# Pairing the row-maximum matmuls of an attention kernel on the two halves of TensorE's rows

## The chip, the cores and the metric

The kernel runs on one core of a Trainium2 chip. The metric is the device time of one execution in microseconds; the time before is 5090.72 us, the median of three runs (5082.02 to 5095.88). TensorE is called PE here, VectorE DVE, ScalarE ACT, GpSimd POOL and SyncE SP.

## The reference

The kernel computes a transformer block on 4096 tokens of width 256: attention of 16 heads (16 wide) over all tokens with a relative-position bias, a layer norm, two layers of windowed attention with a gated feed-forward part, and another layer norm. The change lies in the first attention:

```
qh, kh, vh = split(q @ in_proj_weight.T + in_proj_bias)      # 16 heads of width 16
scores = einsum('bhid,bhjd->bhij', qh / sqrt(d), kh)
rel    = clip(pos[None, :] - pos[:, None], -64, 64) + 64
bias   = take_along_axis(einsum('bhid,rd->bhir', qh, rel_pe), rel)
attn   = softmax(scores + bias, axis=-1)
out    = einsum('bhij,bhjd->bhid', attn, vh)
```

The softmax needs the maximum of each query's row over all 4096 keys before the exponentials.

## The kernel before

`project_heads` makes queries, keys and values of all heads and stores queries and keys in HBM, each cut into three bf16 parts (high, middle, low) so that sums of bf16 products keep the precision of f32. A product q k is then a sum of six products of parts, which stand below one another on 96 rows of PE (`Q_PARTS` and `K_RUNS` say which part stands on which 16 rows; `ROWS` is 96).

`attend` works in chunks of 512 queries of one head: 16 heads x 8 chunks = 128 chunks, in a loop of two chunks a pass. A chunk has two kinds of score matmuls. The *maxima* (`max_group`) put 128 queries on the columns of PE and stream 512 keys; DVE reduces each result of 128 x 512 to one maximum per query (`bank_max`). A chunk has 32 of them, and they run ahead: in slots 0 to 15 of a chunk stand the last sixteen of the next chunk, in slots 16 to 31 the first sixteen of the one after. Where queries and keys are near, one or two further matmuls of 128 columns (`near_window` times an identity) add the bias. The *scores* (`score`) have the keys on the columns and the queries streaming; the row maximum, negated, enters them through two further rows (98 in all). ACT takes the exponential of two key tiles at a time (`exp_pair`, 16 a chunk, numbered 0 to 15), DVE adds the near bias to pairs 2, 3, 4, 5 and 10 before (`near_add`), and PE multiplies the result with the values (`pv_quad`): four key tiles side by side on four strips of 32 columns of PE, in f32. This is a group of weighted values.

PE's order is written out in `chunk`: eight turns, each of one `pv_quad`, four maxima and four scores of the tiles two turns later. In turns 0 and 1 a block of 16 small matmuls (`make_bias`) makes a piece of the near bias of a chunk nine chunks on, which ACT copies out of PSUM after exponentials 5 and 7 (`keep_bias`); this stops nine chunks before the end. In turn 5 the found maxima are turned to rows (`max_to_rows`), and at the end of turn 7 `sum_quadrants` turns the finished chunk's output.

The maxima share three PSUM banks (`shared_ps`) with these. `SHARED_USES` lists all uses of a chunk in order, and use i takes bank i modulo 3; `bank_free` makes PE wait until the use three places earlier has been read, by DVE for a maximum, by ACT for a bias block (`bias_read`). DVE goes through the slots in order, with the near additions of pair 4 ahead of slot 2, of pair 5 ahead of slot 3, of pair 10 ahead of slot 14, and of pairs 2 and 3 of the next chunk ahead of slots 30 and 31.

SP loads keys in four pieces (three transfers each), queries twice (for scores and for maxima, six transfers each) and values for the chunk after next.

Of the kernel before, what the change touches and what calls it, by code (L numbers as in the profile page):

```python
# [22 lines left out]
P = 128  # L23
# [11 lines left out]
CH = 512  # L35
# [4 lines left out]
Q_PARTS = (0, 0, 0, 1, 1, 2)  # L40
K_RUNS = (3, 2, 1)
# [3 lines left out]
MROWS = 2  # L45
VW = D + 1
# [265 lines left out]
def attend(nc, q_parts, k_parts, v_wide, ident, w_out_T, b_out, ident_f, out_weights, out_bias, v_bias, b_in,  # L312
# [12 lines left out]
    SLOT_SCORES = ((0, 1), (2, 3), (), ())  # L325
# [10 lines left out]
    CLEARED = 12  # L336
# [8 lines left out]
    with ExitStack() as ctx:  # L345
# [4 lines left out]
        max_queries = [sb(f"max_queries{i}", [ROWS, CH], BF16) for i in range(2)]  # L350
# [23 lines left out]
        SHARED_USES = (max_uses[:4] + [("bias", 0)] + max_uses[4:8] + [("bias", 1)]  # L374
                       + max_uses[8:ROWS_SLOT] + [("rows", 0)] + max_uses[ROWS_SLOT:] + [("sum", 0)])
# [41 lines left out]
        def load_max_queries(eng, n, par):  # L417
            h, c = place(n)
            for t, which in enumerate(Q_PARTS):
                eng.dma_start(max_queries[par][t * D:(t + 1) * D, :],  # L420
                             q_parts[bass.ds(h, 1), which * D:(which + 1) * D, bass.ds(c * CH, CH)]
                             ).then_inc(max_queries_in[par], 16)

        @block.sync
        def _(sp):
            sp.dma_start(ident_f[:], ident).then_inc(consts_in, 16)

            def load_keys(n, par, j):
# [3 lines left out]
                for run in K_RUNS:  # L432
# [4 lines left out]
                    row += rows  # L437

# [46 lines left out]
        def _(pool):  # L485
# [15 lines left out]
            pool.memset(one_b[:], 1.0).then_inc(cleared, 1)  # L501
            pool.wait_ge(cleared, CLEARED)

# [51 lines left out]
        def _(pe):  # L555
# [16 lines left out]
            def max_group(n, par, k, bank, first=False):  # L572

                t, g = k % TPC, k // TPC
                if k == 0:
                    pe.wait_ge(window_ready, n + 1)
                if k == 0 or first and k == TPC:
                    pe.wait_ge(max_queries_in[par], (n // 2) * QUERY_DMAS + QUERY_DMAS)
                if first and k == TPC:
                    pe.wait_ge(keys_in[par][0], 48)  # L580
                if t == 0:
                    last_tile = TPC * g + 2 * TPC - 2
                    for j, (a, b, _) in enumerate(PIECES):
                        if a <= last_tile < b or (g == 0 and j == 0):
                            pe.wait_ge(keys_in[par][j], (n // 2) * 48 + 48)
                near = {0: [(0, t + 1, P), (1, t + 2, 0)],
                        TILES // TPC - 1: [(TPC - 1, t, 2 * P)]}.get(g, [])
                mm = pe.matmul(bank, max_queries[par][:, t * P:(t + 1) * P],  # L588
                               keys[par][0:ROWS, (t + TPC * g) * P:(t + TPC * (g + 1)) * P],
                               start=True, stop=not near)  # L590
                for i, (pos, slab, u) in enumerate(near):
                    mm = pe.matmul(bank[:, pos * P:(pos + 1) * P], near_window[par][:, slab, u:u + P],  # L592
                                   ident_b[:], start=False, stop=i == len(near) - 1)
                mm.then_inc(max_ready, 1)

# [8 lines left out]
            def score(n, par, c):  # L604
# [10 lines left out]
                mm = pe.matmul(out[:, 0:cut], keys[par][:, tile * P:(tile + 1) * P],  # L615
                               queries[par][:, 0:cut], start=True, stop=True)
                if cut < CH:
                    mm = pe.matmul(out[:, cut:CH], keys[par][:, (tile + TILES) * P:(tile + TILES + 1) * P],
# [34 lines left out]
            def max_slot(n, par, bias, slot, ahead):  # L653

# [4 lines left out]
                bank_free(n, bias, "max", slot)  # L659
                bank = shared("max", slot)  # L660
                if k < MAX_GROUPS:
                    max_group(n + 1, 1 - par, k, bank)
                else:
                    max_group(n + 2, par, k - MAX_GROUPS, bank)

            def chunk(n, par, bias, ahead):


                for turn in range(QUADS):
                    pv_quad(n, par, turn)  # L670
                    for i in range(4):
                        slot = 4 * turn + i
                        if slot == ROWS_SLOT and ahead:
                            if ahead == 2:
                                bank_free(n, bias, "rows", 0)
                            max_to_rows(n + 1, 1 - par)
# [1343 lines left out]
```

## Time and profile before

| what | before |
|---|---|
| runs | 5082.02 to 5095.88 us, median 5090.72 |
| profiled execution, its span | 5090.4 us, 115530 instructions |
| PE busy | 4873.3 us (96%) |
| DVE busy | 4096.8 us (80%) |
| ACT busy | 3113.8 us (61%) |
| POOL busy | 1024.1 us (20%) |
| DMA | 243.96 MB, 48 GB/s |

The page gives one time for the profiled execution, its span. Weight loads have a row of their own (PEld) and lie beside the matmuls. A matmul's record is longer than the distance to the next one, since matmuls are pipelined, so a busy PE is not PE at its peak and distances between starts say more than durations. DVE's instructions overlap by a little in the same way.

### The profile page before, as it was taken

To read this page: it belongs to the slowest core of one execution; us is meant where nothing else is said; L and a number is where in the kernel's file an instruction comes from. 1 tells how busy PE (TensorE), PEld (TensorE's weight loads), DVE (VectorE), ACT (ScalarE), POOL (GpSimd) and SP (SyncE) were. 2 spreads that over 40 slices of the span, in tenths; PEclk is the share of its full clock that TensorE was granted. 3 is DMA by queue.
4 is the path that set the end of the run, shared out by engine and by line. 5 is a ranking of instruction groups with operands and counts; after the bars stand their busy time and mean duration, and the time that the engine had idled before them with its cause. 6 is when DMAs were issued, how large, how long until landed. Compare 5 with 4: busy or idle time off the path is not lost. (4 is left out here: it accounts for less than half of the span.)

```text
span 5090.4 us, 115530 instructions
## 1 busy us (share of the span) xinstructions
PE 4873.3 (96%) x33636; PEld 2498.8 (49%) x33636; DVE 4096.8 (80%) x8742; ACT 3113.8 (61%) x4636; POOL 1024.1 (20%) x828
## 2 busy tenths in 40 slices
PE   7799999999999999999999999999899989899899
PEld 4333333333333333333333333333688867688776
DVE  7588888888888888888888888897688844688755
ACT  5366666666666666666666666666666722566621
POOL 3311111111111111111111111110433310233210
PEclk8699999999999999999999999999899999999999
DMA  6422212122222221221212211122300000000000
GB/s 197 87 51 59 57 51 56 50 57 59 52 55 55 53 56 51 59 56 51 56 50 57 59 51 51 50 54 62 109 1 0 13 6 0 19 0 0 21 25 21
DMA packets 255914, 243.96 MB, mean 48 GB/s; under 512 B 86413, under 2 KB 199249, under 8 KB 253905
## 3 DMA queue, kind: packets, MB, share of 16 engines
q1 hardware_dynamic: 244592, 214.83, 16.1%
q0 software_dynamic: 8976, 26.77, 2.6%
q10 hardware_dynamic: 2256, 1.21, 0.1%
q8 instruction: 51, 0.84, 0.1%
q14 instruction: 39, 0.31, 0.0%
HBM read 210.72 MB, written 31.72 MB: 48 GB/s over the span
## 5 line engine op out<-in xcount | busy, mean ns | idle before, releaser
L840 DVE TENSOR_REDUCE group_max<-shared_ps 128x1 f32<-128x512 f32 x4048 | 2672.0, 686 | 388.7 <-PE shared_ps L588 316.6
L755 ACT ACTIVATE probs<-scores 128x1024 f32<-128x1024 f32 x2048 | 1986.8, 1022 | 985.5 <-DVE scores L815 707.1
L588 PE MATMUL shared_ps<-keys,max_queries 96*128 96x512 bf16 x4052 | 1406.8, 382 | 1.9 <-DVE group_max L840 1.0
L615 PE MATMUL scores<-queries,keys 98*128 98x512 bf16 (+3 forms) x4096 | 1224.5, 370 | 4.6 <-ACT probs L755 2.9
L630 PE MATMUL out_ps<-probs,values 128*17 128x512 f32 x8192 | 1078.9, 598 | 5.3 <-ACT probs L755 0.6
L588 PEld LDWEIGHTS shared_ps<-keys,max_queries 96*128 96x128 bf16 x4052 | 389.0, 96 | 1095.6 <-DVE group_max L840 599.4
L309 POOL TENSOR_TENSOR near_window<-near_bias,one_f 128x1536 bf16<-128x1536 f32 x128 | 351.6, 2747 | 2736.3 <-DVE max_parts L834 2127.8
L615 PEld LDWEIGHTS scores<-queries,keys 98*128 98x128 bf16 x4096 | 366.1, 98 | 304.6 <-ACT probs L755 60.6
L1608 ACT ACTIVATE sim_prob<-sim_prob,shift,norm 128x256 f32<-128x256 f32 x512 | 300.6, 591 | 23.7 <-DVE shift L1810 22.8
L641 PEld LDWEIGHTS shared_ps<-block_q,block_table 96*128 96x128 bf16 x4096 | 235.5, 114 | 106.5 <-issue 66.1
L641 PE MATMUL shared_ps<-block_q,block_table 96*128 96x32 bf16 x4096 | 274.6, 233 | 0.2
L815 DVE TENSOR_TENSOR scores<-scores,near_bias 128x192 f32<-128x192 f32 (+2 forms) x768 | 245.2, 334 | 32.2 <-PE scores L615 17.2
L630 PEld LDWEIGHTS out_ps<-probs,values 128*17 128x17 f32 x8192 | 136.1, 95 | 274.6 <-issue 232.2
L592 PE MATMUL shared_ps<-ident_b,near_window 128*128 128x128 bf16 x1524 | 252.2, 219 | 0.0
L1805 DVE CUSTOM_DVE_ANT_0 sim_prob<-quad,mask 128x256 f32<-128x256 f32 x512 | 181.8, 420 | 45.5 <-issue 45.0
L1674 ACT ACTIVATE gate<-quad,b 128x512 f32<-128x512 f32 x96 | 66.1, 689 | 236.9 <-PE quad L1529 236.9
L592 PEld LDWEIGHTS shared_ps<-ident_b,near_window 128*128 128x128 bf16 x1524 | 150.0, 98 | 121.8 <-issue 0.8
L1343 POOL TENSOR_TENSOR rot_a<-rot_a,rot_b 128x512 f32<-128x512 f32 x64 | 82.2, 1285 | 601.5 <-DVE rot_b L1736 601.5
L1587 ACT ACTIVATE squares<-bank 128x512 f32<-128x512 f32 x128 | 75.6, 591 | 202.1 <-PE bank L1403 201.8
L1541 PE MATMUL bank<-w,hidden 128*128 128x256 f32 (+1 forms) x768 | 190.5, 391 | 1.4 <-DVE hidden L1890 1.4
L1346 POOL TENSOR_TENSOR norm<-norm,layer_expo 128x16 f32<-128x16 f32 x64 | 186.4, 2912 | 11.1 <-DVE norm L1746 8.7
L746 ACT ACTIVATE near_bias<-shared_ps 128x512 f32 (+1 forms) x256 | 152.2, 595 | 50.3 <-PE shared_ps L641 50.3
(206 smaller groups left out, 5700.8 us busy)
## 6 DMA issues: line engine op xcount, KB each, us to landing
keys<-k_parts SPq DMA_DIRECT2D x384, 96.0 KB, 2.1
values<-v_wide SPq DMA_DIRECT2D x448, 68.0 KB, 1.9
keys<-k_parts SPq DMA_DIRECT2D x384, 64.0 KB, 2.0
keys<-k_parts SPq DMA_DIRECT2D x128, 132.0 KB, 2.4
head_q<-q_parts POOLq DMA_DIRECT2D x96, 128.0 KB, 5.3
keys<-k_parts SPq DMA_DIRECT2D x384, 32.0 KB, 1.8
queries<-q_parts SPq DMA_DIRECT2D x768, 16.0 KB, 1.7
max_queries<-q_parts SPq DMA_DIRECT2D x762, 16.0 KB, 1.6
```

Of the source, the lines that this page charges most:

```text
L309: return pool.tensor_tensor(out, in_, ones[:].to_broadcast(list(in_.shape)), ALU.mult)
L588: mm = pe.matmul(bank, max_queries[par][:, t * P:(t + 1) * P], keys[par][0:ROWS, (t + TPC * g) * P:(t + TPC * (g + 1)) * P], start=True, s ...
L592: mm = pe.matmul(bank[:, pos * P:(pos + 1) * P], near_window[par][:, slab, u:u + P], ident_b[:], start=False, stop=i == len(near) - 1)
L615: mm = pe.matmul(out[:, 0:cut], keys[par][:, tile * P:(tile + 1) * P], queries[par][:, 0:cut], start=True, stop=True)
L630: mm = pe.matmul(out_ps[32 * i:32 * i + VW, :], values[par][:, ORDER[4 * q + i], :], probs[(2 * q + i // 2) % 4][:, i % 2, :], start=q == ...
L641: mm = pe.matmul(shared("bias", half)[:, i * TILES:(i + 1) * TILES], block_table[par][:, BLOCK_U - 1 - u:BLOCK_U - 1 - u + P], block_q[par ...
L755: act.activation(probs[s % 4][:], scores[s % 2][:], ACT.Exp).then_inc(exp_done, 1)
L815: ins = dve.tensor_tensor(part, part, near_bias[:, bass.ds(h % 2, 1), bass.ds(c * TPC + slab, 1), u:u + b - a], ALU.add)
L840: dve.tensor_reduce(group_max[par][:, k:k + 1], bank, AX.X, ALU.max).then_inc(max_read, 1)
L1346: pool.tensor_tensor(norm[par][:], norm[par][:], expo[:, 0:2 * LHEADS].rearrange("p (h a) -> p h a", a=1), ALU.pow).then_inc(S.norm_ready, 1)
L1541: mm = pe.matmul(res, hidden[0:rows, i, w * P:(w + 1) * P], w2[0:rows, i, :], start=i == 0, stop=i == HT - 1)
L1608: ins = act.activation(prob[:, h, :], sim[:, h, :], ACT.Exp, bias=shift[:, head:head + 1], scale=norm[par][:, head, :], accum_out=total[:, ...
```

## The change

The 96 rows are dealt out anew, and keys and queries of the maxima get 16 more rows, behind the two that carry the row maximum in the scores (zeros stand in these for the maxima). A maximum then takes four products of parts: the even slots those on rows 0 to 63, the odd slots those on rows 64 to 113. The two halves of PE's rows hold one maximum each. The scores still take all six products.

In `chunk` the four maxima of a turn become two pairs: one behind the weighted values, before the scores, and one behind the scores and the bias block, in front of the next weighted values. Both matmuls of a pair come after the waits for both their banks. The near matmuls stand behind the pair's tiles in the first pair, ahead of them in the second. `SHARED_USES` follows the new order, so bias blocks stand two slots earlier in it. The maxima of the first two chunks, made ahead of the loop, stay single.

```diff
-Q_PARTS = (0, 0, 0, 1, 1, 2)
-K_RUNS = (3, 2, 1)
+Q_PARTS = (0, 0, 0, 1, 2, 1)
+K_RUNS = (3, 1, 2)
+EXTRA = ROWS + MROWS
+ALL_ROWS = EXTRA + D
+MAX_HALVES = (slice(0, 64), slice(64, ALL_ROWS))
+MAX_Q_ROWS = ((0, 0), (D, 0), (2 * D, 0), (3 * D, 1), (4 * D, 0), (5 * D, 0), (EXTRA, 1))
-        SHARED_USES = (max_uses[:4] + [("bias", 0)] + max_uses[4:8] + [("bias", 1)]
-                       + max_uses[8:ROWS_SLOT] + [("rows", 0)] + max_uses[ROWS_SLOT:] + [("sum", 0)])
+        SHARED_USES = (max_uses[:2] + [("bias", 0)] + max_uses[2:6] + [("bias", 1)]
+                       + max_uses[6:ROWS_SLOT] + [("rows", 0)] + max_uses[ROWS_SLOT:] + [("sum", 0)])
...
+                sp.dma_start(keys[par][EXTRA:ALL_ROWS, a * P:b * P],
+                             k_parts[bass.ds(h, 1), 0:D, bass.ds(c * CH + a * P, (b - a) * P)]
+                             ).then_inc(keys_in[par][j], 16)
...
+            for i in range(2):
+                pool.wait_ge(cleared, CLEARED - 2 + i)
+                pool.memset(max_queries[i][ROWS:EXTRA, :], 0.0).then_inc(cleared, 1)
...
+            def max_tile(par, k, bank, near_stands=False):
+                t, g = k % TPC, k // TPC
+                rows = MAX_HALVES[k % 2]
+                return pe.matmul(bank, max_queries[par][rows, t * P:(t + 1) * P],
+                                 keys[par][rows, (t + TPC * g) * P:(t + TPC * (g + 1)) * P],
+                                 start=not near_stands, stop=True, skip_group_check=True)
...
+            def max_pair(n, par, k, banks, near_first):
+                max_waits(n, par, k)
+                near = bool(near_of(k))
+                if near and near_first:
+                    for i in range(2):
+                        max_near(par, k + i, banks[i], opens=True)
+                for i in range(2):
+                    mm = max_tile(par, k + i, banks[i], near_stands=near and near_first)
+                    if not near or near_first:
+                        mm.then_inc(max_ready, 1)
+                if near and not near_first:
+                    for i in range(2):
+                        max_near(par, k + i, banks[i]).then_inc(max_ready, 1)
...
-            def max_slot(n, par, bias, slot, ahead):
+            def max_slots(n, par, bias, slot, ahead):
                 k = LEAD + slot
                 if ahead < (1 if k < MAX_GROUPS else 2):
                     return
-                bank_free(n, bias, "max", slot)
-                bank = shared("max", slot)
+                for i in range(2):
+                    bank_free(n, bias, "max", slot + i)
+                banks = (shared("max", slot), shared("max", slot + 1))
+                near_first = slot % 4 == 2
...
                 for turn in range(QUADS):
                     pv_quad(n, par, turn)
-                    for i in range(4):
-                        slot = 4 * turn + i
-                        if slot == ROWS_SLOT and ahead:
...
-                        max_slot(n, par, bias, slot, ahead)
-                        for c in SLOT_SCORES[i]:
-                            if turn < QUADS - 2:
-                                score(n, par, 4 * (turn + 2) + c)
-                            elif ahead:
-                                score(n + 1, 1 - par, 4 * (turn - QUADS + 2) + c)
+                    if 4 * turn == ROWS_SLOT and ahead:
...
+                    max_slots(n, par, bias, 4 * turn, ahead)
+                    for c in range(4):
+                        if turn < QUADS - 2:
+                            score(n, par, 4 * (turn + 2) + c)
+                        elif ahead:
+                            score(n + 1, 1 - par, 4 * (turn - QUADS + 2) + c)
                     if bias and turn < 2:
                         bank_free(n, bias, "bias", turn)
                         make_bias(n + NEXT_GEN, (par + NEXT_GEN) % 2, turn)
+                    max_slots(n, par, bias, 4 * turn + 2, ahead)
```

On PE, from the first bias block of a chunk to the place in turn 1 where the bank of that block is waited for, the order before is as follows (`shared_ps` are the three banks, the small 128x32 matmuls the bias block, those into `out_ps` the weighted values, the ISA row at L566 the wait for ACT's copy):

```order
L641 MATMUL shared_ps1<-block_q1,block_table1 128x32 x16
L630 MATMUL out_ps<-probs2,values0 17x512 x2
L630 MATMUL out_ps<-probs3,values0 17x512 x2
L564 REGISTER_ALU
L588 MATMUL shared_ps2<-keys1,max_queries1 128x512
L611 REGISTER_ALU
L615 MATMUL scores0<-queries0,keys0 128x512 x2
L564 REGISTER_ALU
L588 MATMUL shared_ps0<-keys1,max_queries1 128x512
L611 REGISTER_ALU
L615 MATMUL scores1<-queries0,keys0 128x512 x2
L566 ISA
```

Now the same stretch, where the wait for ACT's copy is the ISA row at L579, reads:

```order
L689 MATMUL shared_ps2<-block_q1,block_table1 128x32 x16
L577 ISA
L577 REGISTER_ALU
L611 MATMUL shared_ps0<-keys1,max_queries1 128x512
L611 MATMUL shared_ps1<-keys1,max_queries1 128x512
L678 MATMUL out_ps<-probs2,values0 17x512 x2
L678 MATMUL out_ps<-probs3,values0 17x512 x2
L579 ISA
L577 REGISTER_ALU
L611 MATMUL shared_ps2<-keys1,max_queries1 128x512
L611 MATMUL shared_ps0<-keys1,max_queries1 128x512
```

Before, two maxima and four scores of turn 1 stand between the weighted values and the wait for the copy; now the wait stands directly behind the weighted values, and two maxima of turn 0 have moved behind the bias block.

On PE, turn 2, whose weighted values end just before the first row, was in this order up to the next weighted values:

```order
L564 REGISTER_ALU
L588 MATMUL shared_ps<-keys,max_queries 128x512
L611 REGISTER_ALU
L615 MATMUL scores<-queries,keys 128x512 x2
L564 REGISTER_ALU
L588 MATMUL shared_ps<-keys,max_queries 128x512
L611 REGISTER_ALU
L615 MATMUL scores<-queries,keys 128x512 x2
L566 REGISTER_ALU
L588 MATMUL shared_ps<-keys,max_queries 128x512
L564 REGISTER_ALU
L588 MATMUL shared_ps<-keys,max_queries 128x512
```

After the change, turn 2 stands in this order, from its weighted values (`out_ps`) to the next:

```order
L678 MATMUL out_ps<-probs,values 17x512 x4
L579 REGISTER_ALU
L577 REGISTER_ALU
L611 MATMUL shared_ps<-keys,max_queries 128x512 x2
L659 REGISTER_ALU
L663 MATMUL scores<-queries,keys 128x512 x2
L659 REGISTER_ALU
L663 MATMUL scores<-queries,keys 128x512 x2
L577 REGISTER_ALU x2
L611 MATMUL shared_ps<-keys,max_queries 128x512 x2
L678 MATMUL out_ps<-probs,values 17x512 x4
```

The four maxima have become two pairs around the four scores, and each pair has its two waits ahead of both matmuls. DVE's and ACT's instructions keep their order.

## Rows read from the trace of the kernel before

**Rows 1.** The page's first line: span and instructions.

```profile
span 5090.4 us, 115530 instructions
```

**Rows 2.** Attention stretch: us; PE, PEld, DVE, ACT, POOL busy; PEclk, DMA share, GB/s.

```profile
1000.00:2000.00 1000.00, 998.54 (x6975) 385.45 (x6978) 875.37 (x1675) 671.94 (x761) 175.60 (x147) 1.00 0.23 55
```

**Rows 3.** The joining of a chunk's maxima (L823), first and last start.

```profile
L823 DVE TENSOR_REDUCE row_max<-group_max x103: 206/208/213, 407.4 to 3088.4; 128x4 f32<-128x32 f32 x103
```

**Rows 4.** PE in order of time: start us, us, engine, line, instruction; turn 6.

```profile
2015.95 1.05 PE L630 MATMUL out_ps<-probs,values 128*17 128x512 f32 x8
2016.94 0.39 PE L588 MATMUL shared_ps<-keys,max_queries 96*128 96x512 bf16 x1
2017.17 0.60 PE L615 MATMUL scores<-queries,keys 98*128 98x512 bf16 x2
...
2018.25 0.60 PE L588 MATMUL shared_ps<-keys,max_queries 96*128 96x512 bf16 x2
2018.78 1.05 PE L630 MATMUL out_ps<-probs,values 128*17 128x512 f32 x8
```

**Rows 5.** DVE in order of time, its maxima in turns 4 and 6.

```profile
2012.68 1.29 DVE L840 TENSOR_REDUCE group_max<-shared_ps 128x1 f32<-128x512 f32 x2
...
2017.37 2.59 DVE L840 TENSOR_REDUCE group_max<-shared_ps 128x1 f32<-128x512 f32 x4 [0.23 <-PE shared_ps L588]
```

**Rows 6.** PE in order of time, a later layer with 64-row matmuls (L1426).

```profile
3637.39 0.60 PE L1447 MATMUL bank<-ident_f,inv_wide 128*128 128x128 f32 x4
3638.51 2.06 PE L1426 MATMUL quad<-k_T,q_T 64*128 64x128 f32 x32 [0.52 <-ACT k_T L1598]
3640.49 0.50 PE L1403 MATMUL bank<-wqkv_hi,hT_a_hi 128*128 128x512 f32 x1
```

**Rows 7.** All engines in order of time, turns 0 and 1, around the bias blocks.

```profile
2000.03 0.49 DVE L815 TENSOR_TENSOR scores<-scores,near_bias 128x192 f32<-128x192 f32 x2
...
2001.60 0.59 ACT L746 ACTIVATE near_bias<-shared_ps 128x512 f32 x1
...
2002.25 0.60 PE L588 MATMUL shared_ps<-keys,max_queries 96*128 96x512 bf16 x2
...
2002.69 1.07 PE L641 MATMUL shared_ps<-block_q,block_table 96*128 96x32 bf16 x16
2003.70 1.05 PE L630 MATMUL out_ps<-probs,values 128*17 128x512 f32 x8
```

**Rows 8.** Waits from 1000 to 3700 us: us in total, times, longest.

```profile
PEld shared_ps L588 <- ACT near_bias L746: 16.8, 45, 0.4
```

**Rows 9.** PE in order of time, first maxima of turns 0 and 2.

```profile
2023.16 0.39 PE L588 MATMUL shared_ps<-keys,max_queries 96*128 96x512 bf16 x1
...
2030.88 0.39 PE L588 MATMUL shared_ps<-keys,max_queries 96*128 96x512 bf16 x1
```

**Rows 10.** All engines in order of time, turns 2 to 5.

```profile
2004.68 0.39 PE L588 MATMUL shared_ps<-keys,max_queries 96*128 96x512 bf16 x1
...
2007.51 0.39 PE L588 MATMUL shared_ps<-keys,max_queries 96*128 96x512 bf16 x1
...
2009.31 0.22 DVE L815 TENSOR_TENSOR scores<-scores,near_bias 128x64 f32<-128x64 f32 x1
...
2009.72 3.84 ACT L755 ACTIVATE probs<-scores 128x1024 f32<-128x1024 f32 x4 [2.16 <-DVE scores L815]
...
2012.91 1.05 PE L630 MATMUL out_ps<-probs,values 128*17 128x512 f32 x8
...
2014.12 0.39 PE L588 MATMUL shared_ps<-keys,max_queries 96*128 96x512 bf16 x1
```

**Rows 11.** DVE in order of time, turn 7.

```profile
2021.45 0.35 DVE L815 TENSOR_TENSOR scores<-scores,near_bias 128x192 f32<-128x192 f32 x1
...
2022.64 0.68 DVE L840 TENSOR_REDUCE group_max<-shared_ps 128x1 f32<-128x512 f32 x1
```

**Rows 12.** Key transfers of SP (L434) ahead of the loop: ns min/median/max.

```profile
L434 SPq DMA_DIRECT2D keys<-k_parts x24: 411/422/826, 148.9 to 164.0; - x24
```

More of the change, by code:

```diff
@@ L335, in attend @@
     MAX_GROUPS = TPC * (TILES // TPC)
-    CLEARED = 12
+    CLEARED = 14
     VALUE_SPANS = (((0, 8), (8, 8), (16, 8), (24, 8)), ((0, 4), (4, 8), (12, 8), (20, 8), (28, 4)))
@@ L349, in attend @@
         queries = [sb(f"queries{i}", [ROWS + MROWS, CH], BF16) for i in range(2)]
-        max_queries = [sb(f"max_queries{i}", [ROWS, CH], BF16) for i in range(2)]
+        max_queries = [sb(f"max_queries{i}", [ALL_ROWS, CH], BF16) for i in range(2)]
         values = [sb(f"values{i}", [P, TILES, VW]) for i in range(2)]
@@ L418, in load_max_queries @@
             h, c = place(n)
-            for t, which in enumerate(Q_PARTS):
-                eng.dma_start(max_queries[par][t * D:(t + 1) * D, :],
+            for row, which in MAX_Q_ROWS:
+                eng.dma_start(max_queries[par][row:row + D, :],
                              q_parts[bass.ds(h, 1), which * D:(which + 1) * D, bass.ds(c * CH, CH)]
@@ L570, in bank_free, with max_waits @@
                     pe.wait_ge(sum_read, m + 2)
-            def max_group(n, par, k, bank, first=False):
+            def max_waits(n, par, k, first=False):
                 t, g = k % TPC, k // TPC
@@ L584, in max_group, with near_of @@
                         if a <= last_tile < b or (g == 0 and j == 0):
-                            pe.wait_ge(keys_in[par][j], (n // 2) * 48 + 48)
-                near = {0: [(0, t + 1, P), (1, t + 2, 0)],
+                            pe.wait_ge(keys_in[par][j], (n // 2) * KEY_DMAS + KEY_DMAS)
+            def near_of(k):
+                t, g = k % TPC, k // TPC
+                return {0: [(0, t + 1, P), (1, t + 2, 0)],
                         TILES // TPC - 1: [(TPC - 1, t, 2 * P)]}.get(g, [])
-                mm = pe.matmul(bank, max_queries[par][:, t * P:(t + 1) * P],
-                               keys[par][0:ROWS, (t + TPC * g) * P:(t + TPC * (g + 1)) * P],
-                               start=True, stop=not near)
@@ new lines, in max_near, with max_group @@
+            def max_near(par, k, bank, opens=False):
+                mm = None
+                for i, (pos, slab, u) in enumerate(near_of(k)):
+                    mm = pe.matmul(bank[:, pos * P:(pos + 1) * P], near_window[par][:, slab, u:u + P],
+                                   ident_b[:], start=opens and i == 0, stop=True, skip_group_check=True)
+                return mm
+            def max_group(n, par, k, bank, first=False):
+                max_waits(n, par, k, first)
+                mm = max_tile(par, k, bank)
+                mm = max_near(par, k, bank) or mm
+                mm.then_inc(max_ready, 1)
```

28 lines of the change are left out of this document (15 added, 13 removed).

## The prediction

> **What bounds the kernel now.** I read the share of each engine by stage first, then PE's, VectorE's and ScalarE's instructions in order of time over one chunk, then the waits. The whole profiled span is 5090.4 us [rows 1]; the median of the runs shown is 5090.7, so sums are made against the span and carry over unchanged. In the attention stage PE works 998.5 of 1000 us and VectorE 875 [rows 2]. A chunk is marked by the one reduction that joins its maxima: 103 of them lie between 407.4 and 3088.4 us, so 26.28 us each [rows 3]. Of 128 chunks 119 also build the near-bias of a later one (two blocks of 16 small matmuls, in turns 0 and 1); the last nine do not.
>
> A chunk has eight turns. I measure a turn from the first maximum behind one group of weighted values to the first behind the next, and call them t0 to t7; maxima are numbered by slot, four a turn. A plain turn (t6) runs from 2016.94 to the same place after 2018.78, 2.82 us [rows 4]: the weighted values take 0.99 to the first maximum (2015.95 to 2016.94), eight 512-column matmuls follow 0.22 apart (two in 0.60, where one is 0.38 long), and the step from the last of them (2018.47, the second of the two that begin at 2018.25) to the next weighted values is 0.31. That is 0.09 above the spacing: a price for going from the full array to the four column strips. VectorE reads a maximum every 0.61 (two in 1.29, one being 0.68 long), so four need 2.44, and it stands 0.23 waiting for PE at the turn's start [rows 5]. A plain turn is thus bound by PE, with VectorE 0.4 us behind it.
>
> **The change part by part.** *Pairs.* The nearest rows to two 64-row matmuls on the two halves are the similarities of the later layers, which alternate halves: 32 records in 2.06 us, one 0.27 long, so 0.058 apart, where 128-row matmuls of the same width and type are 0.11 apart (four in 0.60) [rows 6]. Two therefore run in the time of one. Bound from the other side: no overlap, 0.44 a pair in place of 0.22. I take overlap. Leaving the halves costs about 0.1: the last similarity begins at 3638.51 + 2.06 - 0.27 = 3640.30 and the full-array matmul behind it at 3640.49, 0.19 where 0.11 would do [rows 6]. I take 0.10 for a passage between half and full array, between nothing and 0.16 (what a 512-column record of 0.38 outlasts its spacing by [rows 4]).
>
> The Trainium skill (TensorEngine Tiling (Array Packing), Key Properties) says that changing the tiling mode drains the TensorE. It speaks against this change, which doubles the passages per turn from two to four; the rows agree that there is a price, of 0.08 to 0.10, and a full drain would lie near the upper bound.
>
> *A plain turn* loses two streams of 0.22 and gains two passages of 0.10: 2.82 - 0.23 = 2.59. VectorE needs 2.44, so PE still bounds it. The three shared banks do not hold it up: the pair in front needs the first slot of the pair behind read, 0.43 (matmul start to VectorE, 2016.94 to 2017.37 [rows 4, 5]) + 0.68 + 0.06 = 1.17 after the pair, and PE arrives at 0.32 + 0.88 + 0.10 = 1.30.
>
> *t0 is where the change costs.* The first bias block now stands ahead of slots 2 and 3 and takes the third bank; the next user of that bank is slot 4, in the first pair of t1. Before, slots 4 and 5 came between, and the wait for ScalarE to copy the block out cost 16.8 us in all over some 100 chunks [rows 8]. Counting from the first pair: passage and stream 0.32, four score matmuls 0.88, bias block 1.01 with its passage (2002.69 to 2003.70 [rows 7]), so the pair of slots 2 and 3 starts at 2.21. VectorE takes slot 2 at 2.64 and, being in order, only then (0.61 on, 3.25) adds the near-bias to score pair 5, which before did not wait for a bias block. From that addition to the matmul that ScalarE's copy releases the trace shows 2000.03 to 2002.25, 2.22 us: addition, exponential, copy, and 0.06 to PE [rows 7]. So slot 4 starts at 5.47. PE alone would be there at 2.21 + 0.31 + 0.99 = 3.51: it stands 1.96 us. Queued behind it are score pairs 6 and 7, the second bias block and the next weighted values; ScalarE and VectorE run dry with it.
>
> *t1.* PE needs 3.51 by the same sum. Slot 8 takes the bank of the second bias block: score pair 6 is ready at 0.32 + 0.22 + 0.38 = 0.92, two exponentials take 1.92 (four in 3.84 [rows 10]), the copy 0.59 + 0.06: 3.5 and a little lag, 3.58. Before, t0 and t1 together are 2023.16 to 2030.88, 7.72 us [rows 9]; now 5.47 + 3.58 = 9.05: +1.33.
>
> *t2 to t7* take 2004.68 to 2023.16 before, 18.48 us [rows 10, 9]. Now t2, t5, t6: 2.59 each. t3 has four near matmuls of 128 columns, 0.06 each: 2.82. In t4 eight of them, and a wait: score pair 13 needs exponential 11. The near addition that releases exponential 10 ends 2.02 after t3's first maximum (2007.51; 2009.31 + 0.22), and two of the four exponentials that start at 2009.72 end 1.92 later, 4.13 after that maximum [rows 10]; t4 starts at 2.82, so pair 13 at 1.31 + 0.06 = 1.37, then 0.44 of scores, 0.23 near, 0.10 passage: tiles of slots 18 and 19 at 2.14. Slot 20's pair needs slot 19 read: 0.43 + 0.61 + 0.68 + 0.06 more, 3.92. (PE alone: 2.14 + 0.31 + 1.21, the last from 2012.91 to 2014.12.) In t7 the pair of t0 needs slots 30 and 31 read, where slot 0 needed 30 alone: slots 28, 29 end VectorE's queue at 0.43 + 2 x 0.61 = 1.65, near addition, slot 30 and the next addition take 1.19 (2021.45 to 2022.64), slot 31 0.68 [rows 11], 0.06: 3.58. Sum 3 x 2.59 + 2.82 + 3.92 + 3.58 = 18.09: -0.39.
>
> *The sum.* A chunk with bias becomes 9.05 + 18.09 = 27.14, +0.86 against 26.28. 119 x 0.86 = 102.3; nine without bias at -0.39: -3.5. Before the first maximum SP issues one more key transfer for each of two pieces, 0.42 each [rows 12]: +1; the two small clears end before those keys land. The fifth key transfer per piece and one more query transfer are 5 issues of 0.42 in a chunk of 27 us, and the list of waits [rows 8] has none of PE on a DMA in this stage: nothing, and 2 us a chunk if SP were late. The shorter contraction (64 and 50 rows for 96) changes no duration. In all +100: 5190 us.
>
> **Rivals.** *Passages dearer.* At 0.16, two of the four are dearer by 0.06 each in t0 to t3, t5, t6: some 0.75 a chunk, +89 on top: 5279. The step of 0.19 speaks against it; that it is measured with other types speaks for it. *Passages free* between halves and full array: 0.2 less in t0 and t3, 0.1 to 0.15 in t1, t2, t5, t6 (ScalarE's copy and VectorE hold them up there), nothing in t4 and t7, where reads decide: -0.86 a chunk, 5088. *No overlap*, so that the change does not do what it says: 0.22 more for each of 16 pairs, less what t4 and t7 hide and with the stall of t0 staying: about +3 on the present chunk: 5450; rows 6 speak against it. *The other side:* the copy of the bias block is off PE's path, as it nearly is now. Then t0 is 3.51 in place of 5.47 and a chunk 25.18: -1.10 x 119 - 3.5 + 1 = -133: 4957. It decides at 1.30 us: so soon behind the pair of slots 2 and 3 would the copy have to be done, and the chain measured here is 3.26. For it speaks only how small that wait is today.
>
> **How the numbers follow.** Measurement tells about 0.3%, 15 us. Forecast 0.68 (alone 5145 to 5240, by 0.4 us a chunk of errors in the waits); dearer passages 0.12; no overlap 0.05; free or nearly free passages 0.09, of which 0.06 end within 15 us and 0.03 above; other side 0.06. Slower 0.88, same 0.06, faster 0.06. The range 5115 to 5275 leaves out the other side, no overlap and half of the dearest and the cheapest passages.
>
> **What would show it.** Right: PE's first maximum of t1 waits for ScalarE's copy about 2 us, some 230 us in all; the two matmuls of a pair start within 0.01 us; t6 falls to about 2.6 and t0 grows to about 5.5; chunks of 27.1 us. Wrong: a wait on that copy under 1 us; pairs 0.22 apart; a plain turn above 2.7; a granted clock below 1.00 behind the new stall, which the span before cannot show.

## The result, and the profile after

The changed kernel takes 5478.53 us (median of four runs, 5474.4 to 5482.14) beside 5088.7 us for the kernel before on the same chip (5082.02 to 5095.88): 1.0767 times the time, interval 1.0752 to 1.0782. That is 390 us slower; forecast were 100. The sign was right, the size was not, and the result lies above the range.

The page of the changed kernel, its row of shares, the row of the granted clock, and the row of the maxima:

```profile
PE 4938.9 (90%) x33636; PEld 2336.2 (43%) x33636; DVE 4081.8 (74%) x8742; ACT 3112.7 (57%) x4636; POOL 1024.2 (19%) x830
...
PEclk8698989999999989898999999999989999999999
...
L611 PE MATMUL shared_ps<-keys,max_queries 64*128 64x512 bf16 x4052 | 853.1, 416 | 304.4 <-ACT near_bias L794 245.8
```

PE was 96% busy before and is 90% now. The last row has the stall that the prediction named: PE stands idle 245.8 us in front of maxima, for ScalarE's copy of the bias block (forecast: some 230). That is well below 390, so a second loss is in it. The clock row hints at it, and the windows of the attention stage say it (columns as in [rows 2]; the second window is the end of the loop, where chunks have no bias block):

```profile
1000.00:2000.00 1000.00, 909.53 (x6191) 300.57 (x6189) 774.28 (x1488) 596.83 (x676) 149.73 (x126) 0.90 0.21 54
...
3720.00:3960.00 240.00, 222.11 (x1426) 71.33 (x1419) 194.04 (x389) 160.03 (x183) 32.15 (x14) 1.00 0.25 72
```

Where [rows 2] has a granted clock of 1.00, it is 0.90 now, and 1.00 again once there are no bias blocks. The joining reduction of a chunk, which answers to [rows 3], gives the pitch:

```profile
L871 DVE TENSOR_REDUCE row_max<-group_max x112: 206/210/215, 403.4 to 3686.9; 128x4 f32<-128x32 f32 x112
```

(3686.9 - 403.4) / 111 = 29.58 us a chunk, 3.30 more than the 26.28 before; 119 x 3.30 = 393. The last nine joins, in chunks without a bias block, lie 24.72 apart (3718.0 to 3915.8) instead of 25.06 (3324.8 to 3525.3), and nine such chunks give back 3. The whole difference lies in the chunks with a bias block.

One of them in order of time, all engines, from the maxima of t0 to those of t2:

```profile
1688.01 0.39 PE L611 MATMUL shared_ps<-keys,max_queries 64*128 64x512 bf16 x2
...
1690.54 1.05 PE L678 MATMUL out_ps<-probs,values 128*17 128x512 f32 x8
1690.64 0.69 DVE L888 TENSOR_REDUCE group_max<-shared_ps 128x1 f32<-128x512 f32 x1
...
1691.25 0.49 DVE L863 TENSOR_TENSOR scores<-scores,near_bias 128x192 f32<-128x192 f32 x2
...
1692.82 0.59 ACT L794 ACTIVATE near_bias<-shared_ps 128x512 f32 x1
...
1693.65 0.39 PE L611 MATMUL shared_ps<-keys,max_queries 64*128 64x512 bf16 x2 [2.06 <-ACT near_bias L794]
...
1696.40 1.91 PE L678 MATMUL out_ps<-probs,values 128*17 128x512 f32 x8
...
1698.78 1.89 PE L663 MATMUL scores<-queries,keys 98*128 98x512 bf16 x4
```

Up to 1693.65 this is the chain of the prediction: slot 2, the addition to pair 5 behind it, exponential, copy, and PE released after 2.06 us (forecast 1.96). Only its last link is longer: the copy ends at 1692.82 + 0.59 = 1693.41 and PE follows 0.24 later, where 0.06 was taken, so the first maxima of t0 and t1 lie 5.64 apart and not 5.47. Behind it come rows that no forecast had. The weighted values at 1690.54 take 1.05, those at 1696.40 take 1.91; four scores take 1.04 at full rate (they do at 1693.98) and 1.89 at 1698.78. The same stretch in windows shows why; the clock is the third number from the right:

```profile
1686.00:1691.60 5.60, 5.30 (x47) 2.25 (x45) 5.05 (x14) 2.77 (x3) 0.00 (x0) 1.00 0.25 58
1691.60:1693.60 2.00, 0.00 (x0) 0.00 (x0) 0.72 (x3) 1.71 (x3) 0.00 (x0) 1.00 0.12 38
1693.60:1695.80 2.20, 2.15 (x22) 1.45 (x22) 1.29 (x2) 1.10 (x2) 0.00 (x0) 0.83 0.40 104
1695.80:1697.50 1.70, 1.70 (x13) 0.26 (x10) 1.00 (x2) 1.33 (x2) 0.00 (x0) 0.50 0.42 113
...
1701.00:1703.00 2.00, 2.00 (x15) 0.48 (x14) 1.29 (x2) 0.87 (x1) 0.00 (x0) 0.79 0.00 0
```

PE does nothing for 2 us at a clock of 1.00, starts again at 1.00, and only then falls to 0.50 (1.2 of its 2.4 GHz), while it is fully busy; it gets the full rate back within the last window. In chunks 1 to 118 the record of the granted clock has 118 such falls, 676 us in all, 3.4 or 6.8 us at all but one. Had PE been the limit all that time, that would cost half of it, 338 us.

In mean turn lengths (first of the weighted values to the next, chunks 2 to 109) the loss has its place:

| kernel | t0 | t1 | t2 | t3 | t4 | t5 | t6 | t7 | sum |
|---|---|---|---|---|---|---|---|---|---|
| before | 3.90 | 3.83 | 2.83 | 3.06 | 3.33 | 3.05 | 2.82 | 3.47 | 26.28 |
| changed | 3.70 | 6.05 | 4.37 | 2.97 | 3.41 | 3.06 | 2.60 | 3.43 | 29.58 |

t1, which counted this way holds the stall, and t2 carry all of it. In t2 slot 8 waits for the copy of the second bias block, but in the stretch shown that copy ends at 1697.12 and slot 8 starts at 1698.24, so it does not explain the 4.37.

### The profile page after: what moved, and what is told of

Its sections match the earlier page's. It is cut to its first block and busy times, and to the rows that moved or that the text cites. A ratio compares the mean times of both kernels' runs of the same rounds, so it can differ in the third digit from the quotient of the medians.

```text
span 5480.3 us, 116951 instructions
## 1 busy us (share of the span) xinstructions
PE 4938.9 (90%) x33636; PEld 2336.2 (43%) x33636; DVE 4081.8 (74%) x8742; ACT 3112.7 (57%) x4636; POOL 1024.2 (19%) x830
## 5 line engine op out<-in xcount | busy, mean ns | idle before, releaser
L888 DVE TENSOR_REDUCE group_max<-shared_ps 128x1 f32<-128x512 f32 x4048 | 2642.5, 685 | 794.8 <-PE shared_ps L611 706.2
L678 PE MATMUL out_ps<-probs,values 128*17 128x512 f32 x8192 | 1194.5, 657 | 7.3 <-ACT probs L803 0.6
L663 PE MATMUL scores<-queries,keys 98*128 98x512 bf16 (+3 forms) x4096 | 1176.3, 399 | 11.6 <-ACT probs L803 5.0
L611 PE MATMUL shared_ps<-keys,max_queries 64*128 64x512 bf16 x4052 | 853.1, 416 | 304.4 <-ACT near_bias L794 245.8
L611 PEld LDWEIGHTS shared_ps<-keys,max_queries 64*128 64x128 bf16 x4052 | 201.1, 94 | 1506.6 <-DVE group_max L888 906.7
L663 PEld LDWEIGHTS scores<-queries,keys 98*128 98x128 bf16 x4096 | 343.8, 101 | 495.1 <-issue 260.6
L689 PEld LDWEIGHTS shared_ps<-block_q,block_table 96*128 96x128 bf16 x4096 | 257.8, 117 | 76.1 <-issue 17.6
L863 DVE TENSOR_TENSOR scores<-scores,near_bias 128x192 f32<-128x192 f32 (+2 forms) x768 | 245.3, 335 | 31.7 <-PE scores L663 17.1
L618 PE MATMUL shared_ps<-ident_b,near_window 128*128 128x128 bf16 x1524 | 173.1, 222 | 0.0
L1938 DVE SCALAR_TENSOR_TENSOR hidden<-quad,b,gate 128x512 f32<-128x512 f32 x96 | 71.1, 747 | 119.2 <-ACT gate L1722 116.5
```

The costliest lines, as they stand in the source:

```text
L611: return pe.matmul(bank, max_queries[par][rows, t * P:(t + 1) * P], keys[par][rows, (t + TPC * g) * P:(t + TPC * (g + 1)) * P], start=not ...
L663: mm = pe.matmul(out[:, 0:cut], keys[par][0:EXTRA, tile * P:(tile + 1) * P], queries[par][:, 0:cut], start=True, stop=True)
L678: mm = pe.matmul(out_ps[32 * i:32 * i + VW, :], values[par][:, ORDER[4 * q + i], :], probs[(2 * q + i // 2) % 4][:, i % 2, :], start=q == ...
L689: mm = pe.matmul(shared("bias", half)[:, i * TILES:(i + 1) * TILES], block_table[par][:, BLOCK_U - 1 - u:BLOCK_U - 1 - u + P], block_q[par ...
L863: ins = dve.tensor_tensor(part, part, near_bias[:, bass.ds(h % 2, 1), bass.ds(c * TPC + slab, 1), u:u + b - a], ALU.add)
L888: dve.tensor_reduce(group_max[par][:, k:k + 1], bank, AX.X, ALU.max).then_inc(max_read, 1)
```

## The experiments

Four of these runs stand beside a kernel before of 5089.59 us. The other four (the stall in the kernel before, one half, full rows, the addition to pair 10) ran on a second chip, where it took 5094.38. Each ratio is to the kernel before on the same chip.

Two theories: the layout of the pairs costs what the prediction worked out, and the fall of the clock behind the stall is the rest (A); or it lies elsewhere, in waits that the hand count missed or in the half-array work itself, and filling the stall changes little (B).

**PE kept at work through the stall.** Eight further matmuls of 512 columns go into the bank of slot 5, which the pair overwrites, ahead of the wait for the copy. No wait is taken away.

```diff
...
+                if bias and slot == 4:
+                    bank_free(n, bias, "max", slot + 1)
+                    max_waits(n + 1, 1 - par, k)
+                    for i in range(8):
+                        pe.matmul(banks[1], max_queries[1 - par][0:ROWS, 0:P],
+                                  keys[1 - par][0:ROWS, k // TPC * CH:(k // TPC + 1) * CH],
+                                  start=True, stop=True, skip_group_check=True)
...
```

> The changed kernel, with eight more 512-column matmuls of the full 96 rows in turn 1 of each chunk with a bias block, ahead of the wait for ScalarE's copy of the block; they write into the bank of slot 5, which is free by then and is overwritten by slot 5's own matmul. They fill about 1.76 of the 1.96 us for which PE stands there; the wait on the copy itself stays. Theory A (the stall costs twice: 1.96 us itself, and PE's granted clock falls because PE stands): the clock stays 1.00 through the loop, a chunk takes about 27.1 us instead of 29.6, the whole 5170 to 5215 us. Rival B (the pairs keep half of PE's rows idle, and that brings the clock down wherever PE stands): the falls of the clock go on once a chunk, 5450 to 5490 us.

Measured: 5206.32 us (5202.07 to 5208.71), ratio 1.0232 (1.0215 to 1.0249). The clock window and the place of the stall, in order of time:

```profile
1000.00:2000.00 1000.00, 971.27 (x7002) 344.40 (x6999) 837.38 (x1611) 646.95 (x732) 164.33 (x139) 1.00 0.25 59
```

```profile
1599.38 0.39 PE L611 MATMUL shared_ps<-keys,max_queries 64*128 64x512 bf16 x2 [0.15 <-DVE group_max L895]
...
1602.90 1.90 PE L711 MATMUL shared_ps<-keys,max_queries 96*128 96x512 bf16 x8
...
1604.20 0.59 ACT L801 ACTIVATE near_bias<-shared_ps 128x512 f32 x1
1604.85 0.39 PE L611 MATMUL shared_ps<-keys,max_queries 64*128 64x512 bf16 x2
...
1607.71 0.60 ACT L801 ACTIVATE near_bias<-shared_ps 128x512 f32 x1
1608.55 0.39 PE L611 MATMUL shared_ps<-keys,max_queries 64*128 64x512 bf16 x2
```

The first maxima of t1 still come 5.47 us behind those of t0, as forecast, so the chain is as late as before. The eight matmuls (L711) fill the time, the clock stays at 1.00 with no fall in the whole loop, and the chunk falls from 29.58 to 27.32. Work that yields nothing thus saved 272 us, in line with 119 x (29.58 - 27.32) = 269. B falls. What is left, 117 us over before, is what the prediction had put at 100.

Not all of the 2.26 us a chunk is the clock. Between first maxima, in the mean of chunks 2 to 109, t0 falls from 5.64 to 5.46, since PE, at work up to the wait, now follows the copy by 0.06 and not by 0.24. t1 falls from 4.77 to 3.71 and t2 from 3.62 to 2.60; the other turns stay within 0.01. So 0.18 is the later release and some 2.08 the slow clock, 21 and 248 us over 119 chunks.

**The stall brought into the kernel before.** Here nothing is paired and the full rows are used; PE only waits for ScalarE's copy ahead of slot 4, and ScalarE makes a second copy of the block first, into a spare tile.

```diff
...
+                if bias and slot == 4:
+                    pe.wait_ge(bias_read, (n + NEXT_GEN) * 2 + 1)
...
+                for i in range(0 if isinstance(block_no, int) or half else 1):
+                    act.activation(spare[i][:], shared("bias", half), ACT.Copy)
```

> The kernel before the change, with single maxima on the full array, where PE waits for ScalarE's copy of the first bias block already ahead of slot 4, and ScalarE makes one extra copy ahead of it: PE then stands about 2 us in turn 1, as in the changed kernel. Theory A: the clock falls once in nearly every chunk, and a chunk grows by the 2 us and about 2.3 us more: 5560 to 5640 us. Rival B (the half-filled array of the pairs is needed for a fall): the clock stays 1.00, only the 2 us come: 5310 to 5350 us.

Measured: 5629.19 us (5623.62 to 5642.8), ratio 1.1057 (1.1036 to 1.1078). In order of time and in windows:

```profile
1745.16 0.38 PE L589 MATMUL shared_ps<-keys,max_queries 96*128 96x512 bf16 x1 [2.01 <-ACT near_bias L751]
...
1748.74 1.91 PE L631 MATMUL out_ps<-probs,values 128*17 128x512 f32 x8
```

```profile
1742.00:1745.60 3.60, 1.59 (x14) 0.43 (x12) 1.37 (x5) 2.92 (x4) 0.00 (x0) 1.00 0.22 72
1746.00:1748.60 2.60, 2.60 (x21) 1.48 (x19) 2.01 (x4) 2.04 (x2) 0.00 (x0) 0.51 0.09 24
```

The same stall of 2 us with 96-row maxima, one at a time, brings the same fall: 88 of them in chunks 1 to 118, 741 us at half rate. Neither the halves nor the shorter contraction is needed for it.

**The addition to pair 5 ahead of slot 2.** This takes one maximum of 0.6 us out of the chain to the copy.

```diff
-    NEAR_SLOTS = {30: 2, 31: 3, 2: 4, 3: 5, 14: 10}
+    NEAR_SLOTS = {30: (2,), 31: (3,), 2: (4, 5), 14: (10,)}
...
-                    if slot in NEAR_SLOTS:
-                        if NEAR_SLOTS[slot] >= 4:
-                            near_add(n, NEAR_SLOTS[slot])
+                    for s in NEAR_SLOTS.get(slot, ()):
+                        if s >= 4:
+                            near_add(n, s)
...
```

> The changed kernel with one instruction moved on VectorE: the near addition to score pair 5 goes ahead of the maximum of slot 2 (behind the addition to pair 4), so that it no longer waits behind a maximum that waits for the first bias block. ScalarE's copy then comes about 0.5 us earlier and PE stands about 1.5 us instead of 1.96. Theory A: the direct stall shrinks by 0.5 us a chunk, 55 us in all; if 1.5 us no longer bring the clock down about 5140, if they do about 5420. Rival B: 5410 to 5430 with as many falls of the clock.

Measured: 5400.97 us (5399.63 to 5403.27), ratio 1.0616 (1.0598 to 1.0633), some 20 us below what was expected with a clock that still falls, with 113 falls and 594 us at half rate. A shorter stall alone does not bring the clock back: of the 78 us gained, 119 x (6.05 - 5.65) = 48 lie in t1, where the stall is, and some 20 in t2 and t3 (4.26 and 2.91 in place of 4.37 and 2.97).

**The copy ahead of exponential 5 as well.** On top of the last one ScalarE copies the block after exponential 4.

```diff
-                    if bias and s in (5, 7):
-                        if s == 5:
+                    if bias and s in (4, 7):
+                        if s == 4:
+                            act.wait_ge(near_added, n * len(NEAR_PAIRS) + NEAR_PAIRS.index(5) + 1)
...
```

> As the kernel with the early near addition, and ScalarE copies the first bias block right behind exponential 4 instead of 5 (it first waits for the near addition to pair 5, which guards the buffer). PE then stands about 0.6 us at slot 4 and about 0.5 at score pair 7. Theory A: no fall of the clock, turn 1 about 4.2 us, a chunk of 25.7 to 26.0, the whole 5020 to 5060 us. Rival B: clock falls go on, about 5330 us.

Measured: 5090.66 us (5083.77 to 5096.7), ratio 1.0002 (0.9992 to 1.0011): the forecast missed by 30 us and more. The loss of 390 us is gone, but the gain that the pairs should then show is not there. In order of time:

```profile
1556.03 0.59 ACT L794 ACTIVATE near_bias<-shared_ps 128x512 f32 x1
...
1556.86 0.39 PE L611 MATMUL shared_ps<-keys,max_queries 64*128 64x512 bf16 x2 [0.60 <-ACT near_bias L794]
```

PE still stands for the first copy in each chunk, and 0.24 us pass from that copy's end to the pair (1556.62 to 1556.86), where [rows 7] show 0.06. In every second chunk VectorE also leaves about 0.33 us more ahead of the addition to pair 4, put down to no wait, and the pause is 0.93 to 0.96 instead of 0.6. The clock fell 13 times, 44 us in all.

The longest pause of PE in each of chunks 1 to 118, counted from the traces against the falls that begin from its start up to 10 us after its end:

| kernel | pause (us): chunks with it, of these followed by a fall |
|---|---|
| changed | 1.5 to 1.8: 1, 1; 1.8 to 2.1: 117, 117 |
| addition 5 early | 1.5 to 1.8: 60, 55; 1.8 to 2.1: 58, 58 |
| before with the stall | 1.2 to 1.5: 1, 0; 1.5 to 1.8: 59, 30; 1.8 to 2.1: 58, 58 |
| copy early | 0.3 to 0.6: 1, 1; 0.6 to 0.9: 59, 0; 0.9 to 1.2: 58, 12 |
| work in the stall | under 0.3: 118, 0 |

Within a kernel longer pauses bring more falls, but between 1.5 and 1.8 us there are 55 of 60 in one kernel (pauses of 1.51 to 1.52) and 30 of 59 in another, where the pauses are longer (1.69 to 1.78). So the length alone does not decide it; what else does was not settled.

**The bias block behind the second pair.** The order of the banks is that of before again; only the pairs are kept. The next user of the block's bank is then slot 6, in the second pair of t1.

```diff
-        SHARED_USES = (max_uses[:2] + [("bias", 0)] + max_uses[2:6] + [("bias", 1)]
-                       + max_uses[6:ROWS_SLOT] + [("rows", 0)] + max_uses[ROWS_SLOT:] + [("sum", 0)])
+        SHARED_USES = (max_uses[:4] + [("bias", 0)] + max_uses[4:8] + [("bias", 1)]
+                       + max_uses[8:ROWS_SLOT] + [("rows", 0)] + max_uses[ROWS_SLOT:] + [("sum", 0)])
...
+                    max_slots(n, par, bias, 4 * turn + 2, ahead)
                     if bias and turn < 2:
                         bank_free(n, bias, "bias", turn)
                         make_bias(n + NEXT_GEN, (par + NEXT_GEN) % 2, turn)
-                    max_slots(n, par, bias, 4 * turn + 2, ahead)
```

> The changed kernel with the bias blocks back behind the last pair of turns 0 and 1, and the list of bank uses as before the change (slots 4 and 5 again come before the bank of the first block is used anew). Theory A: no wait on the copy above 0.5 us, clock 1.00, turn 0 about 4.0 and turn 1 about 3.9 us by one more passage each, the other turns as in the changed kernel (2.60, 2.86, 3.41, 3.06, 2.60, 3.4): a chunk of 25.7 to 26.1 us against 26.28 before the change, the whole 5015 to 5070 us. Rival B: the clock falls as in the changed kernel, 2.4 us a chunk more, about 5330 us.

Measured: 5050.98 us (5045.98 to 5051.32), ratio 0.9925 (0.9908 to 0.9941), a chunk of 25.96. In order of time:

```profile
1532.43 0.39 PE L611 MATMUL shared_ps<-keys,max_queries 64*128 64x512 bf16 x2 [0.15 <-DVE group_max L888]
...
1535.34 1.05 PE L678 MATMUL out_ps<-probs,values 128*17 128x512 f32 x8
...
1536.33 0.39 PE L611 MATMUL shared_ps<-keys,max_queries 64*128 64x512 bf16 x2
...
1536.77 0.59 ACT L794 ACTIVATE near_bias<-shared_ps 128x512 f32 x1
...
1537.62 0.39 PE L611 MATMUL shared_ps<-keys,max_queries 64*128 64x512 bf16 x2
...
1540.09 0.39 PE L611 MATMUL shared_ps<-keys,max_queries 64*128 64x512 bf16 x2
```

The first pair of t1 follows its weighted values 0.99 behind, with no stall. The copy ends at 1537.36 and its bank is used 0.26 later, when PE has just done the scores. The clock falls once in the loop, behind chunk 118. The pairs, then, gain 0.32 us a chunk on the kernel before, where their bias block does not stand in front of one.

**What the halves and what the order give.** Both of these stand on the last kernel. In the first both matmuls of a pair use rows 0 to 63, so the odd slots take the same four products as the even ones; in the second the tiles use rows 0 to 95 and so the full array, and the queries' rows 64 to 95 are cleared.

```diff
-MAX_HALVES = (slice(0, 64), slice(64, ALL_ROWS))
+MAX_HALVES = (slice(0, 64), slice(0, 64))
```

> The kernel with the bias blocks behind the last pair, and all maxima on rows 0 to 63 (the odd slots then take the four products of parts that the even ones take). The order, the waits and the passages between half and full array stay; only the two matmuls of a pair can no longer run at once. Theory A (the overlap of the halves is what the pairs bring, and pays for the passages): a pair's second matmul starts 0.22 us behind the first, a plain turn grows from 2.60 to 3.03, a chunk by 1.7 to 2.0 us, the whole to 5250 to 5300 us. Rival C (the order alone brings the gain, VectorE bounds the turns): under 60 us more, at most 5110.

```diff
-MAX_HALVES = (slice(0, 64), slice(64, ALL_ROWS))
-MAX_Q_ROWS = ((0, 0), (D, 0), (2 * D, 0), (3 * D, 1), (4 * D, 0), (5 * D, 0), (EXTRA, 1))
+MAX_HALVES = (slice(0, ROWS), slice(0, ROWS))
+MAX_Q_ROWS = ((0, 0), (D, 0), (2 * D, 0), (3 * D, 1), (EXTRA, 1))
...
```

> The kernel with the bias blocks behind the last pair, but each maximum on the full array: 96 rows, of which the queries' last 32 are cleared, so that the same four products count. Order and waits stay, there is neither overlap nor a passage between half and full array. Theory A: a plain turn takes 2.82 us as before the change, the waits of pairs for two banks stay in turns 4, 7, 0 and 1: a chunk of 26.4 to 26.9, the whole 5100 to 5165 us; so the order by itself costs, and halves with their passages gain about 100 us over it. Rival C (order alone gains): below 5080 us.

Measured: 5311.35 us (5303.86 to 5321.9; ratio 1.0432, 1.0415 to 1.045) with one half for both, somewhat above what was expected, and 5140.07 us (5138.1 to 5143.92; 1.009, 1.0073 to 1.0106) with full rows. A plain turn of PE, in order of time, first with one half:

```profile
1660.32 1.05 PE L678 MATMUL out_ps<-probs,values 128*17 128x512 f32 x8
1661.30 0.60 PE L611 MATMUL shared_ps<-keys,max_queries 64*128 64x512 bf16 x2
1661.84 1.04 PE L663 MATMUL scores<-queries,keys 98*128 98x512 bf16 x4
...
1663.34 1.05 PE L678 MATMUL out_ps<-probs,values 128*17 128x512 f32 x8
```

and with full rows:

```profile
1591.94 0.61 PE L611 MATMUL shared_ps<-keys,max_queries 96*128 96x512 bf16 x2
1592.38 1.03 PE L663 MATMUL scores<-queries,keys 98*128 98x512 bf16 x4
```

Two maxima on the full array let the scores begin 0.44 after them, two on one half 0.54: the passage costs 0.10. A plain turn, in the mean of chunks 2 to 109, is 3.02 with one half, 2.82 with full rows, 2.60 with two halves. Two pairs on two halves save 0.42 of the 3.02; two passages cost 0.20 of it. The overlap is worth some 260 us of the whole run (5311.35 against 5050.98). The Trainium skill (TensorEngine Tiling (Array Packing), Theoretical Speedup) gives up to 2 times for a dimension of at most 64; for the pair itself the trace agrees, and the passages take back 0.20 of the 0.42 that a turn gains by it. Against the full rows the halves are worth 89 us, or 84 by the ratios, which leave out the difference between the chips, and the new order without them costs some 46 against before.

**The addition to pair 10 one slot earlier,** on the kernel with the block behind the second pair, since t4 was bound by it.

```diff
-    NEAR_SLOTS = {30: 2, 31: 3, 2: 4, 3: 5, 14: 10}
+    NEAR_SLOTS = {30: 2, 31: 3, 2: 4, 3: 5, 13: 10}
```

> The kernel with the bias blocks behind the last pair, and VectorE's near addition to score pair 10 ahead of slot 13 instead of 14. Exponentials 10 and 11 then come 0.6 us earlier and PE no longer waits 0.4 us for exponential 11 in turn 4. Turn 4 falls from 3.40 to 3.05 us, a chunk from 25.96 to about 25.6, the whole from 5051 to 5000 to 5020 us. If the prediction's account of that wait is wrong, no change against 5051.

Measured: 5038.17 us (5037.25 to 5038.87), ratio 0.9889 (0.9872 to 0.9905): the best of all, 1.1% below the kernel before, but short of what was expected. t4 falls to 3.17 in odd chunks and stays at 3.41 in even ones, where the first pair of t4 stands back (PE in order of time, even and then odd chunk):

```profile
1516.54 1.05 PE L678 MATMUL out_ps<-probs,values 128*17 128x512 f32 x8
...
1517.88 0.39 PE L611 MATMUL shared_ps<-keys,max_queries 64*128 64x512 bf16 x2 [0.29 <-issue]
...
1542.28 1.05 PE L678 MATMUL out_ps<-probs,values 128*17 128x512 f32 x8
...
1543.39 0.39 PE L611 MATMUL shared_ps<-keys,max_queries 64*128 64x512 bf16 x2
```

It starts 1.34 us behind the weighted values in one, 1.11 in the other. The record names no releaser for the 0.29; what it is stays open.

## Why the prediction was wrong, and where it was right

**The step that failed is the price of the stall in t0.** The sum put it at the time that PE stands, 1.96 us, and let everything behind it run at the old rate. The stall was 2.06, as PE followed the copy by 0.24 and not by 0.06. What the stall does to the clock was not in the sum, not among the rivals and not in the range; it stood as half a sentence in the last part, with the remark that the span before cannot show it. Filling the stall takes away 2.26 us a chunk, 272 us in all, and that is the miss of 289 but for 16 us: some 2.08 of the 2.26 is the slow clock behind the stall, 0.18 the later release.

The remark was wrong too. The attention stage of the kernel before has no such pause, but its later layers do. PE there in order of time, at two places, and windows of the same stretches:

```profile
4075.84 1.10 PE L1437 MATMUL quad<-ident_f,sim_prob 128*128 128x128 f32 x8 [2.98 <-ACT sim_prob L1608]
...
4813.15 1.09 PE L1437 MATMUL quad<-ident_f,sim_prob 128*128 128x128 f32 x8 [2.98 <-ACT sim_prob L1608]
```

```profile
4075.80:4090.80 15.00, 8.92 (x72) 7.24 (x72) 2.88 (x5) 6.43 (x14) 2.04 (x2) 1.00 0.11 34
...
4813.10:4814.50 1.40, 1.35 (x10) 1.32 (x11) 0.00 (x0) 1.40 (x5) 0.00 (x0) 1.00 0.00 0
4814.70:4817.90 3.20, 3.20 (x11) 2.56 (x11) 0.20 (x1) 2.15 (x6) 0.00 (x0) 0.50 0.00 0
```

At the second place there is a pause of 2.98, work at 1.00, then 0.50 while PE is fully busy: the picture of t1 after the change, in the trace that the prediction read. At the first the same pause leaves the clock at 1.00 for 15 us. Of seven pauses of 1.7 to 3.0 us that these layers have at a clock of 1.00, five are followed by a fall within 2 us, and the falls there last 3.4 to 17.1 us. A rival "the clock falls behind the stall" could have been priced from this, as an estimate: a fall behind five of seven stalls, 3.4 us each, half of that lost while PE is the limit, 119 x 5/7 x 1.7 = some 145 us on top of 5190, 5335, and more with longer falls. That lies outside the range given. The Trainium skill (TensorE: Matmul & The Clock Gate, A second HAM failure mode: psum-queue depth-cycling) tells of a kernel in which frequent short idle times between groups of matmuls, in a cycle over PSUM banks, made the clock swing between its two levels. The trace agrees in the main: a wait for a PSUM bank, 118 falls, though here it is one pause of 2.06 us a chunk.

**The other steps,** by the kernel with work in the stall, where the clock does not disturb them:

- t0 and t1: forecast 5.47 and 3.58 between first maxima; read 5.47 (1599.38 to 1604.85) and 3.70 (1604.85 to 1608.55). The release of slot 8 after the second copy, 1608.31 to 1608.55, is 0.24 for the 0.06 taken, 0.18 more, and the steps ahead of it are 0.06 shorter together. The 0.12 is most of the difference between the mean chunk, 27.32, and the forecast 27.14.
- Pairs and plain turn: right. In the changed kernel's last chunks, PE in order of time:

```profile
3764.07 0.39 PE L611 MATMUL shared_ps<-keys,max_queries 64*128 64x512 bf16 x2
...
3767.24 0.39 PE L611 MATMUL shared_ps<-keys,max_queries 64*128 64x512 bf16 x2 [0.24 <-issue]
...
3770.80 0.39 PE L611 MATMUL shared_ps<-keys,max_queries 64*128 64x512 bf16 x2 [0.17 <-DVE group_max L888]
3771.12 1.04 PE L663 MATMUL scores<-queries,keys 98*128 98x512 bf16 x4
...
3773.40 0.39 PE L611 MATMUL shared_ps<-keys,max_queries 64*128 64x512 bf16 x2
...
3775.99 0.39 PE L611 MATMUL shared_ps<-keys,max_queries 64*128 64x512 bf16 x2
...
3779.55 0.39 PE L611 MATMUL shared_ps<-keys,max_queries 64*128 64x512 bf16 x2
```

  Two maxima take 0.39 together (their starts lie 2 to 7 ns apart in the record) and the scores follow 0.32 behind, stream and passage, as forecast. t6 is 3773.40 to 3775.99, 2.59 (2.60 in the mean of chunks 2 to 109), as forecast; [rows 4] had 2.82. The rivals "no overlap" and "passages dearer" fall, and "passages free" with them.
- t3 and t4: 2.82 and 3.92 forecast. Here PE starts the first pair of t4 late and t4 ends where it would have, since the addition to pair 10 holds it: first maxima at 3764.07, 3767.24 and 3770.80 are 3.17 and 3.56; in the other chunk of a pass they are 2.95 and 3.78. In the chunk shown each is off by 0.36, their sum by 0.01. That the two errors cancel was not foreseen: that the first pair of t4 comes late was in no step of the prediction.
- t7: 3.58 forecast, 3775.99 to 3779.55 read, 3.56; 3.62 in the mean of chunks 2 to 109.
- Chunks without a bias block: -0.39 forecast, 24.72 - 25.06 = -0.34 measured.
- The other side, the copy off PE's path, was a condition and came about only when the bias block was moved back: 25.96 a chunk. The 25.18 of that rival was 0.8 too low: between first maxima t0 and t1 there are 3.90 and 3.76 (1532.43, 1536.33, 1540.09), not 3.51 and 3.58, as both the pair and the bias block wait for VectorE to read a bank; even chunks lose 0.3 more.

So the layout and the waits were read from the trace of before to within 0.2 us a chunk in their sum, in part by errors that cancel, and one consequence of the stall, of which that trace also held cases, was left out of the sum.

## What to carry to other kernels

Before a change lets PE stand once per chunk, look in the whole trace, other stages included, for pauses of that size and read the granted clock behind them; a stall may cost about its own length once more (2.06 us standing, some 2.08 behind it here), and that falls on the work that follows. Place a bank whose release runs over two other engines where the longest run of PE's other work lies between its writer and its next user. To tell a stall's own time from that of the clock, fill it with matmuls that nobody reads.

## What the runs showed of the hardware that was not expected

- The clock can fall late, with PE busy again: 1.4 us after PE resumes in the stretch shown (1693.65, fall at 1695.03 in the record), 0.6 to 2.2 us after in chunks 1 to 118 of the changed kernel, for 3.4 us (39 of the falls) or 6.8 us (78). In the kernel before with the stall some 30 of the 88 falls begin while PE still stands, up to 0.6 us before it resumes, and they last up to 13.7 us. Pauses of 1.8 to 2.1 us were followed by a fall in 233 of 233 chunks, pauses of 0.59 to 0.61 in one of 60.
- PE follows the end of the first copy by 0.24 us in each of 104 chunks of the changed kernel (1693.41 to 1693.65 in one), where it stands for it, and by 0.06 in each of 113 of the kernel with work in the stall (1604.79 to 1604.85), where matmuls run up to the same wait. That PE stands idle is not the whole of it: at slot 8 of that kernel it is 0.24 too, in each of 112 chunks (1608.31 to 1608.55), though the record has the weighted values running until 1608.42. What decides it there stays open.
- Even and odd chunks, the two of a pass of the loop, differ by 0.2 to 0.3 us at two places, ahead of the addition to pair 4 and ahead of the first pair of t4, without a wait that the record names.
